# The first of four DRAM sums closes early and is read in pieces between row loads; the end in eight pieces

### What is the reference?

```python
x = x + xattn(layernorm(x), ctx, mask, Wq, ..., Wo)      # 16 x 128 tokens, width 256
h = layernorm(x)
scores = softmax(h @ w_cls.T)                            # 64 choices, the first 32 are experts
topk_idx = top_k(scores + bias, 8)
w = normalised scores of the 8 * 1.5
for e in range(32):                                      # at most 128 rows for each expert
    g, u = split(rows_of(e) @ w_gate_up[e])
    y[e] = (silu(g) * u) @ w_down[e]
out = x + sum of w * y over a token's experts, times (1 + weight on choices 32..63)
```

### Which lines change?

In the kernel before, sum 0 takes experts 2, 5, ..., 20, and the last experts, from 21 on, go 1, 2, 3, 1, 2, 3, 1, 2, 3, 2, 3. After, sum 0 takes experts 0, 3, 6, 9 and 12; experts 13 and 14 go to sums 1 and 2, experts 15 to 25 go 3, 1, 2 in turn, and experts 26 to 31 go 2, 3, 2, 3, 2, 3. The read of sum 0 is cut into eight pieces of 256 KB, issued one after each of the row loads of experts 20 to 27, instead of after all row loads. Reads, additions and stores of all sums are in eight pieces instead of four.

```diff
--- before.py
+++ after.py
@@ -61,7 +61,8 @@
 FAR = float(2**20)
 EW = C * 2 * I + H
 RESIDENT = 24
-ACC_OF = [(e + 1) % 3 for e in range(21)] + [1, 2, 3, 1, 2, 3, 1, 2, 3, 2, 3]
+ACC_OF = [e % 3 for e in range(15)] + [3, 1, 2, 3, 1, 2, 3, 1, 2, 3, 1, 2, 3, 2, 3, 2, 3]
+ACC0_LAST = max(e for e in range(E) if ACC_OF[e] == 0)
 
 
 PIECES = [("q", 0), ("kv", 0)] + [("q", g) for g in range(1, NKV)] + [("o", g) for g in range(NKV)]
@@ -169,7 +170,7 @@
         ld_rows, ld_cls, ld_mask, ld_bkv, ld_bias = (sem(n) for n in ("ld_rows", "ld_cls", "ld_mask", "ld_bkv", "ld_bias"))
         ld_x, ld_c, ld_xr = sem("ld_x"), sem("ld_c"), sem("ld_xr")
         ld_w, ld_wl, ld_xe = sem("ld_w"), sem("ld_wl"), [sem(f"ld_xe{n}") for n in range(NXE)]
-        ld_acc = [[sem(f"ld_acc{n}_{c}") for c in range(4)] for n in range(NACC)]
+        ld_acc = [[sem(f"ld_acc{n}_{c}") for c in range(8)] for n in range(NACC)]
 
         table_clear, sums_clear, x2_stored, rows_out = sem("table_clear"), sem("sums_clear"), sem("x2_stored"), sem("rows_out")
         added = [sem(f"added{n}") for n in range(NACC)]
@@ -250,7 +251,7 @@
         c_v = ctx_in.rearrange("b s d -> s b d")
         acc_v = [a[0:T, :].rearrange("(p t) d -> p t d", p=P) for a in accs]
         out_v = out.rearrange("b s d -> s b d")
-        CH = 4
+        CH = 8
         sums = [arena[:, n * B * H:(n + 1) * B * H].rearrange("p (t d) -> p t d", d=H) for n in range(NACC)]
 
 
@@ -344,19 +345,27 @@
 
             sp.wait_ge(rows_out, 16 * K * B)
 
+            def load_sum(n, c):
+                t = slice(c * B // CH, (c + 1) * B // CH)
+                sp.dma_start(sums[n][:, t, :], acc_v[n][:, t, :]).then_inc(ld_acc[n][c], 16)
+
             sp.wait_ge(x2_stored, 16 * NG)
             for e in range(E):
                 if e >= NXE:
                     sp.wait_ge(added[ACC_OF[e - NXE]], adds_through(e - NXE))
                 sp.dma_start(xe[e % NXE], table[e * CAP:(e + 1) * CAP, :]).then_inc(ld_xe[e % NXE], 16)
-
-            for n in range(NACC):
+                if e == NXE + ACC0_LAST:
+                    sp.wait_ge(y_done, -(-B * H // EW))
+                if 0 <= e - NXE - ACC0_LAST < CH:
+                    sp.wait_ge(added[0], 16 * ACC_OF.count(0))
+                    load_sum(0, e - NXE - ACC0_LAST)
+
+            for n in range(1, NACC):
 
                 sp.wait_ge(y_done, -(-(n + 1) * B * H // EW))
                 sp.wait_ge(added[n], 16 * ACC_OF.count(n))
                 for c in range(CH):
-                    t = slice(c * B // CH, (c + 1) * B // CH)
-                    sp.dma_start(sums[n][:, t, :], acc_v[n][:, t, :]).then_inc(ld_acc[n][c], 16)
+                    load_sum(n, c)
             for c in range(CH):
                 t = slice(c * B // CH, (c + 1) * B // CH)
                 sp.wait_ge(summed, c + 1)
```

### Where does the old version spend its time?

The page is one execution under the profiler, slowest core; times in us unless marked ns, Lnnn a source line. Parts: engine busy times, 40 slices in busy tenths (PEclk is TensorE's granted clock), DMA queues, the critical chain, the costliest instruction groups (busy, mean ns, idle before and its releaser), DMA issues.

```text
span 614.3 us, 13423 instructions
## 1 busy us (share of the span) xinstructions
PE 488.2 (79%) x4203; PEld 412.6 (67%) x4203; DVE 434.2 (71%) x1451; ACT 382.2 (62%) x1348; POOL 396.3 (65%) x577
## 2 busy tenths in 40 slices
PE   3889999999999998999899899999764105889600
PEld 2677898988888987888788788888542104666400
DVE  4668989989878887987898798779674301444336
ACT  3578898889877887787778788788741101333100
POOL 1246554556887788688778858877885671877530
PEclk9789999999998999999999999999988556999955
DMA  6800999100600150051010001001600002788989
GB/s 179 295 17 7 306 333 345 34 2 34 227 9 2 58 169 0 0 178 50 0 59 17 7 0 42 8 1 42 207 5 25 10 7 78 117 137 141 215 221 359
DMA packets 57584, 60.58 MB, mean 99 GB/s; under 512 B 7954, under 2 KB 52921, under 8 KB 57540
## 3 DMA queue, kind: packets, MB, share of 16 engines
q1 hardware_dynamic: 46788, 53.69, 27.7%
q0 software_dynamic: 10752, 6.35, 7.2%
HBM read 37.94 MB, written 38.88 MB: 125 GB/s over the span
## 4 chain that ended last, share of the span: by engine, by line
POOL 30%; issue 19%; PE 15%; DVE 13%; DMA 12%; ACT 7%; SPq 2%; POOLq 1%; DVEq 0%
POOL expert_rows L1018 14%; POOL prob L1057 8%; PE bank L371 8%; DMA token_sums<-q_parts 8%; POOL norm L1030 5%; ACT prob L635 4%; PE bank L477 3%; DVE prob L913 2%; PE bank L515 2%; DMA q_parts<-expert_rows 2%; POOL v_l L1037 2%; DVE nb L922 1%; DMA arena<-L_xattn_Wq 1%; DVE pT_l L884 1%; DVE oT_l L889 1%
## 5 line engine op out<-in xcount | busy, mean ns | idle before, releaser
L1057 POOL TENSOR_SCALAR prob<-prob,rps 128x128 f32<-128x128 f32 x256 | 101.2, 395 | 80.2 <-DVE rps L951 63.1
L1018 POOL DMA_INDIRECT expert_rows<-sendbuf,slot_idx x112 | 113.8, 1016 | 34.8 <-issue 28.9
L635 ACT ACTIVATE prob<-prob,nb 128x128 f32<-128x128 f32 x256 | 99.2, 390 | 18.1 <-DVE nb L922 17.8
L371 PE MATMUL bank<-xT_h,arena 128*128 128x256 f16 x512 | 100.2, 283 | 3.1 <-DVE xT_l L748 3.1
L1030 POOL TENSOR_TENSOR norm<-norm_arg,mhalf 128x5 f32<-128x5 f32 x65 | 77.2, 1187 | 29.9 <-DVE norm_arg L898 25.0
L477 PE MATMUL bank<-wo_h,oT_h 128*128 128x256 f16 x256 | 70.5, 275 | 9.7 <-DVE oT_l L889 9.5
L515 PEld LDWEIGHTS bank<-ones,q_sq 128*128 128x128 f32 x512 | 68.2, 195 | 11.5 <-ACT q_sq L619 3.0
L371 PE MATMUL bank<-xT_l,arena 128*128 128x256 f16 x256 | 72.6, 283 | 0.0
L913 DVE SCALAR_TENSOR_TENSOR prob<-bank,norm,mask_sb 128x128 f32<-128x128 f32 x256 | 71.6, 341 | 1.1 <-PE bank L371 1.0
L1074 POOL DMA_INDIRECT token_sums<-q_parts x32 | 49.5, 1547 | 35.1 <-DVE q_parts L975 17.3
L477 PE MATMUL bank<-wo_l,oT_h 128*128 128x256 f16 x256 | 70.4, 275 | 0.0
(11 more groups left out here) (146 smaller groups left out, 1296.2 us busy)
## 6 DMA issues: line engine op xcount, KB each, us to landing
arena<-token_sums SPq DMA_DIRECT2D x16, 512.0 KB, 6.7
token_sums<-zeros SPq DMA_DIRECT2D x3, 2048.0 KB, 8.1
expert_rows<-empty_row SPq DMA_DIRECT2D x1, 4624.0 KB, 20.3
q_parts<-expert_rows SPq DMA_DIRECT2D x32, 144.5 KB, 2.6
arena<-L_ffn_w_gate_up SPq DMA_DIRECT2D x2, 1792.0 KB, 15.8
arena<-L_ffn_w_gate_up SPq DMA_DIRECT2D x2, 1280.0 KB, 19.5
xg<-x SPq DMA_DIRECT2D x8, 256.0 KB, 3.8
cg<-ctx SPq DMA_DIRECT2D x8, 256.0 KB, 2.9
```

Source lines behind the costliest of these rows:

```text
L371: mm = pe.matmul(out_ap, lhsT=w, rhs=m, start=(n == 0), stop=(n == len(terms) - 1))
L635: ins = act_e.activation(p_h, p_h, ACT.Exp, bias=nb[r % 2][:, h:h + 1], accum_out=psm[r % 2][:, h:h + 1])
L1018: pool.indirect_dma_start(out=table, out_offset=bass.IndirectOffsetOnAxis(ap=idx[:, bb, k:k + 1], axis=0), in_=rows[:, bb, :], in_offset=N ...
L1057: ins = pool.tensor_scalar(prob[k][:, h, :], prob[k][:, h, :], rps[k][:, h:h + 1], P_SCALE, ALU.mult, ALU.mult)
```

### How fast was the old version?

| what | value |
|---|---|
| median of 3 runs | 615.52 us |
| the profiled execution's own time | 616.16 us |
| its span | 614.3 us |
| first and last add into a DRAM sum issued | 522.22 and 593.51 us |
| sync queue issues the reads of the sums | from 571.91 us, 29.40 us long |
| first store of the result issued | 606.10 us |
| reads of the sums, each 512 KB, to landing (median) | 6.7 us |

### What was predicted before the run?

The prediction took a chain of indirect adds into the DRAM sums, each waiting on earlier landings, to bound the kernel where the change acts. It summed 615.5 - 4.5 + 2.0 - 0.8 = 612.2 us, range 607.5 to 616.5.

### Did it help?

The kernel now needs 0.57% more time.

The changed kernel takes 617.82 us (median of 13 runs, 617.47 to 621.74); beside it the kernel before took 614.45 us (13 runs, 611.4 to 617.55). The ratio is 1.0057, 95% interval 1.0036 to 1.0079: slower by 0.57%, some 3.4 us, where I had forecast 3.3 us less. The profiled execution of the changed kernel took 617.47 us, with a span of 615.5 us; that of the kernel before 616.16 and 614.3. The two traces differ by 1.2 us only: the one of before is of an execution 1.7 us above its median, the other of one at the lower end of the changed kernel's times.

What follows compares the result with a forecast made beforehand.

Steps and rivals of the forecast that it cites:

- the term of 2.0 us for these bytes: Middle of the expert stage: 2 MB delay adds and row loads by 1.5 to 2.5 us, taken as 2.0.
- an add no longer collides with the first sum's read: After the last row loads: an add's landing falls from 9.73 to about 3.9 us, saving 5.9 us.
- the last landing so comes 4.5 us earlier: End of the chain of adds: the last add lands at 595 instead of 599.5 us, 4.5 us gained.
- the second sum's read, forecast from 576 us on: Late adds: this read starts some 8 us earlier; adds of experts 27 and 28 keep about 8.5 us.
- eight pieces save 0.8 us at the end: End of the kernel: last addition and last store about half as long, 0.8 us gained, for more sync-queue issues.
- the other two terms: 4.5 us gained by the earlier last landing and 0.8 us gained at the end by eight pieces.
- The strongest way to the other side: No room in the middle: full 5.9 us, last six adds 1.5 us more, 617.6 us; slower by over 0.5%: 0.11.

### Why was the prediction wrong?

The main cause of the slowdown is the 2 MB read of the first sum (sum 0) in the middle of the expert stage. There the sixteen DMA engines were already busy 84% of the time, and each row load and each add that a later expert waits for takes longer when 2 MB more go through them: the adds of experts 13 to 24 (experts counted from 0) landed after 4.9 us on the mean instead of 3.9, the row loads beside the pieces after 3.7 instead of 2.6 us. From the issue of the first add to that of expert 24's, here called the 24 adds, it took 53.3 us instead of 47.2. With the same eight reads cut to an eighth of their bytes they took 48.5 us, and the kernel took 614.83 us instead of 617.82 (ratio to the kernel before 1.0003, 0.9980 to 1.0025, instead of 1.0057, 1.0036 to 1.0079).

The step that failed is the term of 2.0 us for these bytes. They cost 4 us or more: from the first add to the first read of the third sum, the stretch that differs least between kernels of one kind, it took 70.2 us with an eighth of the bytes and 74.1 to 74.9 us in three kernels with all of them.

Point by point:

- That an add no longer collides with the first sum's read (9.73 us falls to about 3.9), and that the last landing so comes 4.5 us earlier: the collision went, the gain is not shown at this size. From the add of expert 24 to the last landing it was 30.1 us before and 25.0 after, 5.1 us less; the second sum's read, forecast from 576 us on, began at 579.83 us and still made one add take 8.22 us, for the 8.5 forecast. With the read put back behind all row loads it took 24.4 us from expert 24's add to the first read of the third sum, against 25.1 before and 20.9 changed. But part of this is only a shift: the kernel before with eight pieces alone, whose read collides as ever, had 50.1 us for the 24 adds and 22.2 us behind them. Over both stretches together the three kernels with the read in its old place took 72.3 to 72.7 us and the one with an eighth of the bytes in the middle 70.2, so by this measure moving the read was worth 2.1 to 2.5 us, some 2 us less than forecast.
- That the 2 MB cost 2.0 us in the middle, 0.74 us for a piece once in an add's landing and once in a row load per turn of the eight row buffers: this step failed, and it is the largest miss, 2.0 to 2.7 us by the longer stretch. The 24 adds took 6.0 us more in the two traces, and 3.7 to 4.9 us more than in the kernel with an eighth of the bytes (three kernels with the full 2 MB: 52.2, 53.3 and 53.4 us against 48.5). I took the price of one piece and charged it twice; but several pieces went out close together, three within 3.1 us, and the add that the chain went through beside them took 6.27 us instead of 3.82, the row load before it 4.34 instead of 2.63. The loop (add lands, row buffer free, row load, products, add) is closed, and these delays stand on the chain that ended last. TensorE then waited 2.7 us for the next row load, its granted clock fell to 0.50, the 1.2 GHz level, and one expert's transposes and first products took 2.40 us instead of 1.30, some 1.1 us more on the same chain. These three make up 5.3 of the 6.0 us in that execution. With the pieces issued from ScalarE the clock stayed at 1.00 and the 24 adds took 53.4 us, so the delay does not need the lower clock.
- The room: a DMA share of 0.84 over 17 us leaves 2.7 us of all engines' time. In the last 15 us of the changed kernel the engines moved 359 GB/s at a share of 0.99, so 2 MB need about 5.8 us of all of them (an estimate from these two rows). The bytes did not fit. With half of them the 24 adds took 49.2 us, which would agree with a small room that the first part of the bytes fills; but up to the third sum's first read it was 72.1 us, midway between 70.2 and 74.1, and the medians rose by 1.0 and then 2.0 us (614.83, 615.83, 617.82). So such a room is not shown.
- That eight pieces save 0.8 us at the end: not found. The kernel before, with eight pieces alone, took 616.40 us, ratio 1.0024 (1.0000 to 1.0048). The changed kernel with four pieces at the end took 618.35 us, no less than with eight. The stretch from the first read of the third sum to the end was 19.1 and 19.7 us long in the two kernels with four pieces and 20.4 to 21.2 us in the six with eight. A likely reason, which no run tests by itself, is that the end is full of bytes: in it the engines move 4 MB of reads and 2 MB of stores. The alternation of the last six adds also puts the last two sums' reads closer together: with four pieces they began 2.7 us apart, against 5.0 us before (594.58 and 599.57).
- The sum with what was measured: -2.1 to -2.5 for the moved read and +4.0 to +4.7 for its bytes, both up to the third sum's first read, and +0.7 for the end (20.4 against 19.7) make some 2.2 to 3.3 us (an estimate from these profiles), beside 3.4 us timed. By these figures the bytes' term alone would not have turned the sign: the other two terms were too hopeful as well.
- Where the gain went when the middle was nearly free: with the pieces cut to an eighth, the kernel was no faster than the one before (1.0003, 0.9980 to 1.0025). In its profile the stretch from the first add to the third sum's first read was 2.2 us shorter (70.2 against 72.4) and the one behind it 1.5 us longer (21.2 against 19.7). Single profiles differ by about this much, so it is not traced to one cause.
- The strongest way to the other side that I named: the middle has no room and costs the full 5.9 us, and the alternation of the last six adds 1.5 us more, giving 617.6 us. The measured 617.82 us is beside it, and its first half, no room in the middle, is what happened; but that the numbers agree is in part luck. This sum still holds a gain of 4.5 us and the 0.8 us of the eight pieces, the 1.5 us were not seen (the stretch of the last adds went 5.1 us faster), and it starts at 615.5 where the kernel before took 614.45: it forecast 2.1 us more, and 3.4 were measured. A chance of 0.11 for slower was too small, as the DMA row of the kernel before read 8 and 9 tenths from 547 to 561 us, where the pieces went first.

The place of the reads on the sync queue could have been the cause, since a row load then stands behind a piece. It was not: with the eight pieces issued from ScalarE, one for each expert step, the 24 adds took 53.4 us and the kernel 618.69 us (1.0065, 1.0035 to 1.0094). The Trainium skill says on the page "DMA: Bandwidth & Descriptors", section "Issuing engines are not separate DMA queues", that DMAs started from different engines run on the same 16 DMA engines and interleave, and that another issuing engine saves only sequencer time; this run agrees. The same page of the Trainium skill, section "Queues, rings and completion order", says that each DMA engine takes turns between the queue rows that have work; an add on GpSimd's queue that lands after 6.27 instead of 3.82 us beside reads of the sync queue fits this, though no run here shows the turns.

What stays open: whether the grouping alone is worth anything (with it and eight pieces, but the old place of the read, 1.0014, interval 0.9992 to 1.0036; eight pieces alone 1.0024, interval 1.0000 to 1.0048: the intervals overlap), how much of the 6.0 us between the two traces is spread between executions, as the kernels without the bytes differ by 3 us in that stretch, and whether it is the bytes or the number of packets that cost, as both were cut together.

### What carries over to other kernels?

Moving a transfer away from a collision gains only if the place it goes to has free DMA time. A loop whose latency is made of small DMAs (here 2.6 us row loads and 3.8 us adds) is slowed by what goes beside it: compare the bytes' full-rate time with the free share of that very stretch (here 5.8 us against 2.7), and expect the loop's pace to be hit by what doesn't fit. Where the end of a kernel moves bytes near the full rate, as here, don't count on a gain from finer pieces. To tell "bytes" from "order of issue", keep the issues and shrink the transfer, then move the issues to another queue at full size. And before a gain in one stretch is booked, look at a stretch long enough to hold what it may only have shifted.

### What was not expected of the hardware?

- With 2 MB more going out over some 16 us the DMA share between 545 and 562 us rose only from 0.84 to 0.93, and still the adds of experts 13 to 24 took 4.9 us to land instead of 3.9 on the mean (4.1 with an eighth of the bytes, 4.4 with half). Each is one profile.
- Twice as many reads and stores of half the size did not make the kernel before faster: ratio 1.0024 (1.0000 to 1.0048). In the changed kernel the first store was issued 10.7 us after the third sum's first read instead of 11.5, but the last store's issue ended 16.2 us after it instead of 15.7: the head start was lost on the way.
- In the changed kernel the granted clock of TensorE fell to 0.50, the 1.2 GHz level, from 565.8 to 568.3 us, after the engine had waited 2.7 us for a late row load; four products then took 1.71 us instead of 0.86. On the mean of 562 to 580 us it was 0.91. With the pieces on ScalarE's queue the clock was 1.00 in that stretch and the adds were as late.
